# A recurrent step's candidate kept in a PSUM bank from the second pass on

**Trace summary.** The page is one execution under the profiler, slowest core; times in us unless marked ns, Lnnn a source line. Parts: engine busy times, 40 slices in busy tenths (PEclk is TensorE's granted clock), DMA queues, the critical chain, the costliest instruction groups (busy, mean ns, idle before and its releaser), DMA issues.

```text
span 281.3 us, 9058 instructions; the slowest of 8 cores (277.6 to 281.3 us)
## 1 busy us (share of the span) xinstructions
PE 199.8 (71%) x3694; PEld 130.6 (46%) x3694; DVE 182.0 (65%) x509; ACT 163.0 (58%) x446; POOL 122.5 (44%) x244
## 2 busy tenths in 40 slices
PE   0099979999897777777677776755555567987790
PEld 0034335454556666555566665544433445333340
DVE  0002585787557888866678888666755977588930
ACT  2004752455365777876757678677658475578710
POOL 0002216554353333345566666444688643367100
PEclk9999999999999999999999999999979667799597
DMA  6999996000000044440000454500000000000001
GB/s 130 299 330 331 329 277 205 5 0 3 2 2 2 5 153 151 153 151 2 5 5 7 155 160 149 213 2 1 2 1 3 2 0 1 2 0 0 2 37 47
DMA packets 6591, 23.40 MB, mean 83 GB/s; under 512 B 512, under 2 KB 904, under 8 KB 5392
## 3 DMA queue, kind: packets, MB, share of 16 engines
q1 hardware_dynamic: 6080, 22.55, 25.0%
q10 hardware_dynamic: 464, 0.22, 0.3%
HBM read 22.24 MB, written 0.52 MB: 81 GB/s over the span
## 4 chain that ended last, share of the span: by engine, by line
DVE 32%; PE 31%; ACT 12%; POOL 10%; issue 7%; DMA 4%; SPq 0%; POOLq 0%; DVEq 0%; ACTq 0%
PE banks L527 11%; PE banks L569 9%; DVE inner L959 7%; DMA stage<-w_ih 4%; ACT inner L778 4%; DVE change_hi L986 4%; DVE change_flat L982 4%; DVE share_new L967 4%; DVE inner L955 4%; PE banks L636 3%; ACT reset L771 3%; PE banks L618 2%; PE banks L552 2%; POOL share_old L359 2%; DVE gates L946 1%
## 5 line engine op out<-in xcount | busy, mean ns | idle before, releaser
L569 PE MATMUL banks<-whh_hi,change_hi 128*32 128x256 f16 x848 | 34.5, 285 | 50.0 <-DVE change_hi L986 50.0
L527 PE MATMUL banks<-stage 128*32 128x384 f32 x512 | 48.3, 511 | 13.6 <-DMA stage<-w_ih 13.5
L569 PEld LDWEIGHTS banks<-whh_hi,change_hi 128*32 128x32 f16 x848 | 18.8, 98 | 64.5 <-DVE change_hi L986 62.6
L359 POOL TENSOR_TENSOR share_old<-update,hcur 128x128 f32<-128x128 f32 x52 | 24.9, 478 | 48.6 <-ACT update L773 46.3
L376 POOL TENSOR_TENSOR hcur<-share_new,share_old 128x128 f32<-128x128 f32 x56 | 29.9, 533 | 27.9 <-DVE share_new L967 27.9
L771 ACT ACTIVATE reset<-banks 128x128 f32<-128x128 f32 x53 | 14.6, 276 | 44.6 <-PE banks L569 44.6
L895 ACT ACTIVATE raw<-raw,at 128x512 f32<-128x512 f32 x48 | 31.6, 706 | 0.0
L527 PEld LDWEIGHTS banks<-stage 128*32 128x32 f32 x512 | 16.3, 114 | 32.6 <-issue 31.1
L778 ACT ACTIVATE inner<-inner 128x128 f32<-128x128 f32 x56 | 17.3, 309 | 20.9 <-DVE inner L959 20.7
L888 ACT ACTIVATE scr<-raw 128x512 f32<-128x512 f32 x48 | 29.4, 613 | 0.0
L959 DVE TENSOR_TENSOR inner<-inner,gates 128x128 f32<-128x128 f32 x56 | 26.3, 470 | 3.8 <-POOL gates L351 1.9
(11 more groups left out here) (158 smaller groups left out, 381.9 us busy)
## 6 DMA issues: line engine op xcount, KB each, us to landing
raw<-w SPq DMA_DIRECT2D x12, 1024.0 KB, 5.2
stage<-w_ih SPq DMA_DIRECT2D x4, 768.0 KB, 14.8
stage<-w_hh SPq DMA_DIRECT2D x3, 768.0 KB, 20.0
stage<-x_t SPq DMA_DIRECT2D x1, 1024.0 KB, 8.2
gains<-g SPq DMA_DIRECT2D x1, 1024.0 KB, 29.0
stage<-w_hh SPq DMA_DIRECT2D x2, 384.0 KB, 22.7
gains<-g SPq DMA_DIRECT2D x2, 256.0 KB, 28.4
stage<-x_res SPq DMA_DIRECT2D x1, 512.0 KB, 6.3
```

The costliest lines, as they stand in the source:

```text
L359: pool.tensor_tensor(share_old[:, :], update, before, ALU.mult).then_inc(old_done, 1)
L527: return pe.matmul(x_home(i)[tile(j), P:], xT[:, k, tile(place(i))], wih[:, k, j, :], start=(k == 0), stop=(k == KC - 1), skip_group_check ...
L569: last = pe.matmul(all_sums(t)[tile(j), HN:UPDATE, :], state[:, tile(k)], w[:, k, j, 0:2 * P], start=False, stop=False, skip_group_check=True)
```

**Timings so far.**

| | us |
|---|---|
| median of 3 runs | 282.14 (281.61 to 282.18) |
| profiled execution | 282.77 |
| its span, slowest core (3) | 281.3 |
| spans of the eight cores | 277.6 to 281.3 |

**Computes.**

```python
def cell(h, x):
    gi = x @ W_ih + b_ih
    gh = h @ W_hh + b_hh
    i_r, i_z, i_n = jnp.split(gi, 3, axis=-1)
    h_r, h_z, h_n = jnp.split(gh, 3, axis=-1)
    r = jax.nn.sigmoid(i_r + h_r)
    z = jax.nn.sigmoid(i_z + h_z)
    n = jnp.tanh(i_n + r * h_n)
    h_new = (1.0 - z) * n + z * h
    return (h_new, h_new)
...
x = x + ffn(scan(cell, cond, x))   # rmsnorm, int8 rounding, ternary w1, w2, w3, silu(a) * b
```

**Change tried.** From step 8 on the product, the sum and tanh no longer use the SBUF tile `inner`. The product and the sum go into columns 0 to 127 of bank 4, tanh from there into columns 128 to 255, and share_new's product reads it there. Steps 0 to 7 and the loop for unsettled passes keep `inner`. The x product of step 7 stays in bank 4; those of steps 8 to 15 go to banks 5 and 6 in turn in place of 5 and 4. With that, the product of step 8 is written once seven of them are copied out, not six; the other counts stay.

```diff
-        x_bank, rows_bank = bank[4:6], bank[5:7]
+        x_bank, rows_bank, cand_bank = bank[4:7], bank[5:7], bank[4]
...
+        def candidate_of(mode):
+            if mode in ("base", "change", "last"):
+                return cand_bank[:, 0:P], cand_bank[:, P:2 * P]
+            return inner[:, :], inner[:, :]
...
-            return bank[i] if i < AHEAD - 1 else x_bank[(i - AHEAD + 1) % 2]
+            return bank[i] if i < AHEAD - 1 else x_bank[0] if i == AHEAD - 1 else x_bank[1 + i % 2]
...
-            return i - 1 if i > AHEAD else (i - 2 if i > AHEAD - 2 else 0)
+            return i - 1 if i > AHEAD - 1 else (5 if i == AHEAD - 1 else 0)
...
-                act.activation(inner[:, :], inner[:, :], ACT.Tanh, scale=scale).then_inc(cand_done, 1)
+                added, cand = candidate_of(mode)
+                act.activation(cand, added, ACT.Tanh, scale=scale).then_inc(cand_done, 1)
...
+                added, _ = candidate_of(mode)
                 dve.wait_ge(reset_done, t + 1)
-                if mode == "blind":
-                    dve.tensor_tensor(inner[:, :], reset, bias[:, quarter(0)], ALU.mult).then_inc(inner_a, 1)
-                else:
-                    dve.tensor_tensor(inner[:, :], sums(t, HN), reset, ALU.mult).then_inc(inner_a, 1)
+                dve.tensor_tensor(added, bias[:, quarter(0)] if mode == "blind" else sums(t, HN), reset, ALU.mult)\
+                    .then_inc(inner_a, 1)
...
-                dve.tensor_tensor(inner[:, :], inner[:, :], gates[:, s, quarter(XN)], ALU.add).then_inc(inner_done, 1)
+                dve.tensor_tensor(added, added, gates[:, s, quarter(XN)], ALU.add).then_inc(inner_done, 1)
...
-                dve.tensor_tensor(share_new[:, t % 2, :], inner[:, :], keep_new[:, :], ALU.mult).then_inc(new_done, 1)
+                dve.tensor_tensor(share_new[:, t % 2, :], candidate_of(mode)[1], keep_new[:, :], ALU.mult).then_inc(new_done, 1)
```

**Effect.** New time over old: 0.985, so faster.

| | before | changed |
|---|---|---|
| median of the runs | 282.16 us (281.61 to 282.65) | 277.78 us (276.86 to 278.89) |
| profiled execution | 282.77 us | 278.42 us |
| its span | 281.3 us (core 3) | 276.9 us (core 2) |

The ratio is 0.985, with a 95% interval of 0.980 to 0.989. In a second series of five rounds the changed kernel took 278.15 us beside 282.15 for the kernel before: 0.986, 0.984 to 0.988. The forecast was 277.8. Medians and ratios here leave out the few slow executions, in which the cores of a die show a lower granted clock and take several per cent longer.

A forecast was written before the change was run, and what follows sets the result against it. In steps 11 to 46 one recurrence bounds the kernel, its sum held by POOL. Gains 2.9 + 0.3 + 0.5 - 0.55 + 0.5 + 0.3 + 0.3 + 0.05 = 4.3 us give 277.8 from 282.14; range 274.0 to 280.8.

The forecast's parts named there:

- hcur ahead of change_flat: Plain difference steps: hcur leads by 0.02, change_flat ends at +2.22, 0.05 lost per step; forecast 277.8 us, chance 0.45.
- change_flat ahead: Rival, VectorE stays first at change_flat: 0.23 gained in each of 11 difference steps; 274.5 us, chance 0.28.
- steps 23 and 39: Ends of a pass: PE can't begin share_new's products earlier, so gain 0.
- plain difference steps: Steps 25 to 30 and 41 to 45: change_flat waits behind hcur, 11 x -0.05 = -0.55 us.
- steps 31 to 36: Weight-rounding steps: room_a ends at +1.63, hcur first, change_flat ends +2.22 instead of +2.30; 6 x 0.08 = 0.5 us.
- about 1 us either way: Steps 47 to 55: a different fall of TensorE's granted clock could move the end by this much.
- an input in PSUM adds nothing: Sum and share_new: a PSUM input adds no time, from L955's 276 to 294 ns; both should take 0.29.
- One support: L1106, one PSUM input, takes 734 to 751 ns in eight cases though POOL adds from SBUF for 2.51 us.
- the three rivals built on that bound or on half of it: Bank read while written, 280.6 us, chance 0.10; PSUM input +0.07, 275.5, 0.05; PSUM write +0.14, 285.4, 0.07.
- nearest row is the sigmoid from a bank: tanh: sigmoids from banks take 278 ns against tanh from SBUF at 310, so 0.03 less.
- without a gap: Steps 23 and 39: PE begins share_new's products at 123.40 straight after share_old's eight, so no gain.
- x products: New homes and wait cost 0: copies end at 42.86, PE reaches step 8's product at 43.51.

The follow-up runs named there:

- experiments 4 to 6: On the changed kernel, only the product in the bank, 274.08 us; only sum and tanh there, 282.01 us; the third is experiment 6.
- experiment 2: On the changed kernel, VectorE copies one column before share_new in steps leading to a difference step: 272.76 us, ratio 0.969.
- experiment 7: On the kernel before, only the banks of the later x products and one wait changed, candidate stays in SBUF: 282.51 us, ratio 1.002.
- Experiment 1: On the changed kernel, POOL's hcur also waits for change_flat in steps whose successor works on a difference: 271.79 us, ratio 0.966.
- experiment 6: On the kernel before, all in SBUF, POOL's share_old also waits for the sum in steps 11 to 22: 280.69 us, ratio 0.994.
- experiment 8: Hcur's wait for change_flat on the changed kernel, plus VectorE's second weight rounding moved behind change_flat's transpose in those steps: 273.66 us, ratio 0.971.

**Why the prediction was right, and where its terms were off.**

The total was right, and so was the branch: hcur ahead of change_flat was the forecast, change_flat ahead its nearest rival. What missed are steps 23 and 39, steps 31 to 36 and the size of tanh (each is below), and the plain difference steps lost 0.07 each for 0.05. By groups, from reset to reset in the two profiled executions (before less after), with the forecast:

| steps | measured | forecast |
|---|---|---|
| 8 to 10 | 0.00 | 0 |
| 11 and 22 | 0.35 | 0.3 |
| 12 to 21 | 2.88 (33.15 - 30.27) | 2.9 |
| 23 and 39 | 0.14 | 0 |
| 24 and 40 | 0.45 | 0.5 |
| 25 to 30, 41 to 45 | -0.51 | -0.55 |
| 31 to 36 | 0.36 (20.27 - 19.91) | 0.5 |
| 37 | 0.29 | 0.3 |
| 38 | -0.01 | 0 |
| 46 to share_old of 47 | 0.25 | 0.3 |
| from there to the end | -0.55 | 0.05 |
| start, up to step 8 | 0.75 | 0 |

The last two rows are within what cores of one kernel differ by. No bank of the candidate is in use before step 8, and the 0.75 is there at the reset of step 3 already (43.51 to 42.75), on another core; the eight cores of the kernel before reach it between 40.07 and 43.51. At the end 0.55 was lost: there the mean granted clock of TensorE, which goes between its two levels of 2.4 and 1.2 GHz, was a little lower, as the stretch from share_old of step 47 on shows for before and after (us, then busy time of each engine, clock, DMA share, GB/s).

```profile
204.41:281.30 76.89, 50.79 (x463) 29.21 (x463) 50.72 (x137) 44.29 (x104) 36.05 (x66) 0.80 0.03 9
```

```profile
199.46:276.90 77.44, 51.90 (x460) 30.33 (x463) 50.01 (x138) 44.09 (x104) 35.34 (x66) 0.78 0.03 9
```

Nearly the same matmuls took 51.90 us for 50.79. That the clock makes the 0.55 is not shown: over the eight cores this stretch takes 76.52 to 77.51 us before and 75.43 to 77.44 after, at clocks of 0.78 to 0.89 and 0.78 to 0.88, and the shortest one has 0.81. The prediction had allowed about 1 us either way for this. The two rows happened to cancel nearly, which is luck.

From reset 11 to share_old of step 47 the gain is 4.20 us (122.52 to 118.32) against 4.25 forecast. Part of this closeness is luck as well. Step 43's 0.24, which has a cause of its own (below), and the 0.14 of steps 23 and 39 were not in the sum. They make good what the other plain difference steps (0.20) and steps 31 to 36 (0.14) fell short.

*The sum.* Forecast 0.29, measured 0.30. The freed input was the whole cause of the shorter sum (experiments 4 to 6). Of the step "an input in PSUM adds nothing", the rows of share_new say 0.292 with its first input in a bank. One support was thinner than it was put: L449 multiplies, and only one of the eight L1106 lies inside its 2.51 us (248.88 to 251.39):

```profile
249.32 0.73 DVE L1106 SCALAR_TENSOR_TENSOR late<-banks,st,stage 128x512 f32<-128x512 f32 x1
```

It isn't held, so the reading stands. The Trainium skill, page "SBUF — State Buffer", section "Who interferes with whom", says that outside the two-port modes a VectorE instruction with at most one SBUF input doesn't contend with GpSimd, that one with two contends with a GpSimd instruction that reads SBUF, and that the order of issue decides who is held. By that rule the trace agrees: 0.30 for the sum with one SBUF input, 0.56 with two when POOL is first, and POOL's own instruction at 0.61 when VectorE is.

*Writing PSUM.* I took 0 for VectorE and got 0.01 each (0.30 for 0.29, product and sum), far from the bound of 0.14; the three rivals built on that bound or on half of it are out. A bank read and written by one instruction costs no more than that here.

*tanh.* Forecast 0.28, measured 0.26. The step "nearest row is the sigmoid from a bank" mis-sized it by 0.02: those read a bank and write SBUF. The Trainium skill, page "ScalarE: Activation LUTs", section "Step-by-step: what each stage is for", gives ScalarE the lower latency towards PSUM. The trace agrees in direction: it is 262 ns from bank to bank, 278 from bank to SBUF, 310 from SBUF to SBUF. Sigmoid and tanh differ in function as well as in place, so how much of the gap between 262 and 278 is the place is not shown.

*An input in PSUM.* The sum took 0.30 and share_new 0.29 with their first input in a bank, where the least with both in SBUF is 0.29. The Trainium skill, page "VectorE: DVE Perf Modes", section "The TRN2 errata", has 120 fixed cycles for a PSUM source against 58 for SBUF, by which each would be 0.065 longer as an estimate. The trace disagrees, and the measurement decides.

*hcur first.* share_new at +1.27, hcur at +1.64, change_flat ready at +1.66: the lead of 0.02 that the prediction had found, and it turned the order. change_flat takes 0.58 and ends at +2.24 rather than +2.22.

*Steps 31 to 36* gained 0.06 each, not 0.08: room_a, 0.72 before, is at 0.52, so it ends at +1.63 as reckoned, but change_flat starts at +1.72 and the step is as long as its neighbours, 3.32. The 0.02 is again the end of change_flat, +2.24.

*Steps 23 and 39* were forecast at 0, because PE was held to begin share_new's eight products without a gap, as early as it can. They gained 0.07 each, and the step "without a gap" was misread. In the kernel before those products waited for share_new, which ended at 123.35, 0.05 before they began at 123.40:

```profile
123.06 0.29 DVE L967 TENSOR_TENSOR share_new<-inner,keep_new 128x128 f32<-128x128 f32 x1 [0.38 <-ACT inner L778]
```

In the changed kernel share_new is done (119.08) before even share_old's products begin, and the groups stand 0.25 apart and not 0.29:

```profile
118.79 0.29 DVE L974 TENSOR_TENSOR share_new<-banks,keep_new 128x128 f32<-128x128 f32 x1 [0.33 <-ACT banks L786]
...
119.13 0.43 PE L590 MATMUL banks<-share_old,carry_h 128*32 128x128 f32 x8
...
119.38 0.40 PE L594 MATMUL banks<-share_new,carry_h 128*32 128x128 f32 x8
```

The second group begins 0.04 sooner and takes 0.40 for 0.43, which makes the 0.07.

*Step 43* is a small experiment that nobody made. On every core of the changed kernel share_new starts 0.12 late there (+1.39, its inputs ready as always):

```profile
186.27 0.29 DVE L974 TENSOR_TENSOR share_new<-banks,keep_new 128x128 f32<-128x128 f32 x1 [0.45 <-ACT banks L786]
...
186.59 0.29 DVE L989 TENSOR_TENSOR change_flat<-share_new,room_a 128x128 f16<-128x128 f32 x1
186.64 0.56 POOL L383 TENSOR_TENSOR hcur<-share_new,share_old 128x128 f32<-128x128 f32 x1 [0.19 <-DVE share_new L974]
```

Being late made the step faster: 3.08 in place of 3.32. Without it the steps 41 to 45 would have lost 0.24 more. Why share_new is late there stays open. The record has a lead: within that microsecond, 186 to 187, lies a transfer of one packet on the queue that the page lists as "q14 instruction". In experiment 2, where VectorE has an instruction more in each of these steps, the late share_new (+1.43 for +1.35) and such a packet are in step 41 instead, and step 43 is a plain one. That fetching instructions holds VectorE was not tested.

*x products.* 0 forecast; steps 3 to 11 stood at 38.39 against 38.38 in experiment 7. The slack of 0.65 at step 8's product held.

What the prediction should have drawn from its own finding is the repair. It saw that 0.02 of a lead cost 0.3 a step, and priced it only as a branch. Experiment 1 is the version that beats both kernels: 271.79 us, a ratio of 0.966 to the kernel before where the changed one has 0.985. Steps 46 to 51 were left out of it, because POOL's chain for the root hangs on hcur there; reordering them wasn't tried.

**What to carry to other kernels.**

When an instruction gets faster, look for the next pair that meets on a shared resource and work out who arrives first, to the hundredth of a microsecond. If the unimportant one of the pair is ahead, make it wait for the important one: here one wait on POOL was worth more than the change that uncovered it. Whichever way such a meeting is ended, the next pair moves too. For the sum the bank was better than a wait, 2.96 a step against 3.07 and 3.12, as the wait made share_old meet share_new (experiment 6); but the bank in its turn brought hcur and change_flat together, and there a wait was the cure. And work moved to where an engine looks idle may stand in front of the next step's first instruction (experiment 8).

**What the runs showed that I had not expected.**

A one-column copy of 0.16 us before an instruction of VectorE delays that one by 0.07 only, as the two overlap in the record (129.23 + 0.16 against 129.31). A near tie is decided either way. In the profiled cores of all eleven kernels and runs here, take the pairs of an instruction of VectorE with both inputs in SBUF and one of POOL on share_old, room_a or hcur that start at most 0.10 us apart and overlap. With starts 0.02 apart or more the earlier one was first in every pair, some 200 with POOL ahead and some 360 with VectorE. With POOL ahead by 0.01 it was first in 13 of 14, the exception being; with equal starts VectorE was first in 9 of 12. The same step can fall out differently on two cores of one execution, as step 40 of the kernel before does. Whoever builds on such an order should enforce it.
